# Later second layer and eight-step scales in the first edge stage, and longer lags in the sort, of a two-layer graph network

**Profile.** How to read it: one execution, slowest core, us unless ns; L and a number is a source line. 1 busy time by engine, 2 the same in 40 slices (tenths; PEclk the granted TensorE clock), 3 DMA queues, 4 the chain that set the end, 5 groups by cost and what they waited for, 6 DMA issues and landing times. The chain is left out here.

```text
span 6813.4 us, 115730 instructions
## 1 busy us (share of the span) xinstructions
PE 4582.3 (67%) x23637; PEld 3065.5 (45%) x23638; DVE 4315.9 (63%) x9695; ACT 2790.6 (41%) x11262; POOL 3891.1 (57%) x3928
## 2 busy tenths in 40 slices
PE   1444444443787777777787886765666565999998
PEld 1233323332676666666676754222222222455444
DVE  5555555555666666666666745665666665888888
ACT  2111111111565555556555633221222211877877
POOL 2555555555665555555555513655565554877877
PEclk9666666666798888888888955888888888989988
DMA  7222222222222222222222402322332226000000
GB/s 276 74 86 86 80 80 85 86 77 65 90 80 69 73 69 73 69 71 73 70 70 72 64 26 67 90 80 79 83 84 81 81 78 69 4 5 4 5 4 5
DMA packets 273623, 474.45 MB, mean 70 GB/s; under 512 B 94855, under 2 KB 177978, under 8 KB 273098
## 3 DMA queue, kind: packets, MB, share of 16 engines
q0 software_dynamic: 116224, 244.56, 14.1%
q1 hardware_dynamic: 144742, 188.90, 9.4%
q10 hardware_dynamic: 12132, 35.42, 1.3%
HBM read 375.78 MB, written 92.87 MB: 69 GB/s over the span
## 5 line engine op out<-in xcount | busy, mean ns | idle before, releaser
L1050 POOL DMA_INDIRECT e_u<-u_table,e_rec x932 | 948.8, 1018 | 918.2 <-DVE e_v L1234 680.6
L1650 PE MATMUL m_p_q<-m_q,m_onehot 128*128 128x512 f32 x1864 | 981.5, 680 | 590.4 <-DVE m_onehot L1674 436.4
L1618 POOL DMA_INDIRECT m_q<-x_table,m_rec x932 | 918.3, 985 | 635.9 <-issue 264.2
L700 POOL DMA_INDIRECT records<-b_stage,b_islot x832 | 823.9, 990 | 799.7 <-DVE b_islot L881 565.1
L1694 DVE TENSOR_TENSOR mix_sum<-mix_sum,m_p_q 128x512 f32 x932 | 638.0, 685 | 489.0 <-issue 250.9
L1650 PEld LDWEIGHTS m_p_q<-m_q,m_onehot 128*128 128x128 f32 x1864 | 390.7, 219 | 1180.5 <-issue 1146.7
L1634 ACT ACTIVATE m_q<-m_q,m_rec 128x160 f32<-128x160 f32 x932 | 322.5, 416 | 1243.6 <-DMA m_q<-x_table,m_rec 1112.6
L774 PE MATMUL b_p_all<-b_terms,b_onehot 128*128 128x49 bf16 x4992 | 317.9, 207 | 718.0 <-issue 646.4
L1968 ACT ACTIVATE f_prod<-f_p_u,f_agg 128x64 f32<-128x64 f32 x3136 | 683.4, 380 | 163.9 <-PE f_p_u L1879 148.8
L1192 ACT ACTIVATE e_h_t<-e_p_turn,gb 128x512 f32<-128x512 f32 x466 | 337.1, 773 | 778.2 <-remote 403.7
L845 DVE TENSOR_TENSOR b_sel<-b_p_all,b_masks 128x784 f32<-128x784 f32 x208 | 202.8, 975 | 703.4 <-remote 683.0
(11 more groups left out here) (297 smaller groups left out, 9826.7 us busy)
## 6 DMA issues: line engine op xcount, KB each, us to landing
b_line_b<-edge_lines SPq DMA_DIRECT2D x52, 1024.0 KB
records<-b_pad_rec ACTq DMA_DIRECT2D x1, 33984.0 KB, 92.5
e_rec<-records SPq DMA_DIRECT2D x59, 576.0 KB
m_rec<-records SPq DMA_DIRECT2D x59, 576.0 KB
b_features<-in_edge_attr_dram SPq DMA_DIRECT2D x207, 128.0 KB
e_u<-u_table,e_rec POOLq DMA_INDIRECT x932
m_q<-x_table,m_rec POOLq DMA_INDIRECT x932
records<-b_stage,b_islot POOLq DMA_INDIRECT x832
```

What stands on the lines that cost most here:

```text
L700: nc.gpsimd.indirect_dma_start(dram["rec"], bass.IndirectOffsetOnAxis(ap=islot[0:rows, r, j:j + 1], axis=0), stage[0:rows, r, j, :], None) ...
L1050: nc.gpsimd.indirect_dma_start(u[:, r, j, :], None, dram["u"], bass.IndirectOffsetOnAxis(ap=index[:, q, j, R_COL:R_COL + 1], axis=0)).then ...
L1618: nc.gpsimd.indirect_dma_start(q[:, r, j, 0:QROW], None, dram["x1"], bass.IndirectOffsetOnAxis(ap=index[:, g, j, R_COL:R_COL + 1], axis=0))\
L1650: nc.tensor.matmul(p_q[s.slot(SUMS) * T + j][:, :], onehot[:, s.slot(SUMS), j, :], q[:, r, j, Q_X:QEND], start=True, stop=True).then_inc(s ...
```

**Timings so far.**

| | us |
|---|---|
| median of 3 runs | 6750.06 |
| the runs | 6743.65, 6750.06, 6773.5 |
| the profiled execution | 6815.12 |
| its span | 6813.4 |
| sort, 157 to 1716 us of the span | 1559 |
| first edges, 1716 to 3960 | 2244 |
| first nodes, 3960 to 4226 | 266 |
| second edges, 4226 to 5770 | 1544 |
| second nodes, 5770 to 6813 | 1043 |

**Task.**

```python
logits = leaky_relu(concat(xn[col], xn[row]) @ w_att + b_att)
flow_in = concat(xn[col], edge_attr)                  # 128 + 64
def direction(mask, w1, b1, g1, be1, w2, b2, g2, be2):
    attn = masked_softmax(logits, mask)               # over all edges
    h = relu(layernorm((attn * flow_in) @ w1 + b1, g1, be1))   # 256 wide
    h = relu(layernorm(h @ w2 + b2, g2, be2))                  # 128 wide
    return segment_sum(where(mask, h, 0), row)
flow = concat(direction(row > col, ...), direction(row < col, ...))
x = layernorm(x + block(flow) + block(xn))            # per node
x = layernorm(x + second_layer(x, edges))             # gather, segment sum, tensor product
```

**Patch.** In first edges the second layer (second_product, node_sum, squares2, deviation2, invert2, norm2, shift2, relu2, the adds and both compares) gets one more step of lag; turn_v, relu1 and the first layer keep theirs. The scales are made for 8 steps (`SPAN`) at once, with twice the buffer. `relu1` no longer waits for the second product of two steps earlier.

In sort ACT's node work stands ahead of `tails`, whose lag goes from 1 to 2, `turn_x` on PE from 0 to 2, and `copy_xt`, `make_u`, `copy_u` and `store_u` follow later; ACT and PE have 24 straight steps instead of 16. The semaphores `scattered` are made by the caller.

Finally the formula for the number of groups loses a `+ STEP - 1` that was rounded up twice: 106250 + 98 x 127 over 128 is 927 whole groups, so `GROUPS` goes from 932 to 928, `STEPS` from 233 to 232 and `LOTS` from 59 to 58, in both edge stages.

```diff
-GROUPS = -(-((E + BINS * (P - 1)) // P + STEP - 1) // STEP) * STEP
+GROUPS = -(-((E + BINS * (P - 1)) // P) // STEP) * STEP
...
-def pipeline(eng, total, unroll, stages):
+def pipeline(eng, total, unroll, stages, lead=0):
...
-    lead = -(-(most + unroll) // unroll) * unroll
+    lead = max(lead, -(-(most + unroll) // unroll) * unroll)
...
-                pipeline(sp, CHUNKS, 8, [(0, load_line), (1, load_features), (5, store_u)])
+                pipeline(sp, CHUNKS, 8, [(0, load_line), (1, load_features), (7, store_u)])
...
-                pipeline(act, CHUNKS, 8, [(1, tails), (0, stage_x), (1, copy_xt), (4, copy_u)])
+                pipeline(act, CHUNKS, 8, [(0, stage_x), (3, copy_xt), (6, copy_u), (2, tails)], 24)
...
-                pipeline(pe, CHUNKS, 8, [(1, look_up), (0, turn_x), (2, lambda s: make_u(s, 0)), (3, lambda s: make_u(s, 1)),
-                                         (2, fold), (1, rank)])
+                pipeline(pe, CHUNKS, 8, [(1, look_up), (2, turn_x), (4, lambda s: make_u(s, 0)), (5, lambda s: make_u(s, 1)),
+                                         (2, fold), (1, rank)], 24)
...
-            pipeline(pool, STEPS, WINDOW, [(0, gather), (7, compare)])
+            pipeline(pool, STEPS, WINDOW, [(0, gather), (8, compare)])
...
-            pipeline(pe, STEPS, WINDOW, [(4, turn_ea), (8, second_product), (10, node_sum), (7, turn_v),
+            pipeline(pe, STEPS, WINDOW, [(4, turn_ea), (9, second_product), (11, node_sum), (7, turn_v),
                                          (4, first_product)])
...
-            def scale_lot(s):
-
-                if s.slot(LOT) == 0:
+            def scale_span(s):
+
+                if s.slot(SPAN) == 0:
                     r = s.slot(WINDOW)
-                    engine.wait_ge(turned_lot, s.turn(LOT, LOT, LOT))
-                    A.activation(rec[:, r:r + LOT, :, R_L].rearrange("p s t -> p (s t)"),
...
-                if s.trip is not None or s.at >= 2:
-                    engine.wait_ge(v2_in_psum, s.n(1, -1))
...
-            pipeline(act, STEPS, WINDOW, [(4, scale_lot), (8, relu1), (9, squares2), (9, deviation2), (4, copy_ea),
+            pipeline(act, STEPS, WINDOW, [(4, scale_span), (8, relu1), (10, squares2), (10, deviation2), (4, copy_ea),
                                           (5, squares1), (6, deviation1)])
...
-            pipeline(dve, STEPS, WINDOW, [(10, invert2), (3, turn_lot), (10, norm2), (6, variance1), (5, floor_lot),
-                                          (11, add0), (10, shift2), (11, add1), (5, join), (11, add2), (7, invert1),
-                                          (7, compare), (11, add3), (10, relu2), (7, norm1)])
+            pipeline(dve, STEPS, WINDOW, [(11, invert2), (3, turn_span), (11, norm2), (6, variance1), (5, floor_span),
+                                          (12, add0), (11, shift2), (12, add1), (5, join), (12, add2), (7, invert1),
+                                          (8, compare), (12, add3), (11, relu2), (7, norm1)])
```

More of the change, by code:

```diff
@@ L174, in build @@
         rec_in = [sem(f"rec_in{i}") for i in range(AHEAD)]
+        scattered = [sem(f"scattered{i}") for i in range(4)]
         rows_in = [sem(f"rows_in{i}") for i in range(AHEAD)]
@@ L181, in build @@
             first = lay_first_weights(nc, c)
-            spent = phase_sort(kit, first)
+            spent = phase_sort(kit, first, scattered)
             with ExitStack() as c2:
@@ L613, in phase_sort @@
         features_in = [sem(f"s_features_in{i}") for i in range(4)]
-        scattered = [sem(f"s_scattered{i}") for i in range(4)]
         found, masked, looked, ranked, folded = sem("s_found"), sem("s_masked"), sem("s_looked"), sem("s_ranked"), sem("s_folded")
@@ L982, in phase_first_edges @@
         WINDOW = HOLD * LOT
+        SPAN = 2 * LOT
+        assert WINDOW % SPAN == 0 and STEPS % SPAN == 0
         rec = sb("rec", [P, WINDOW, T, RW])
         index = rec[:, :, :, :].bitcast(I32)
-        turns, floors = sb("turns", [P, 2, LOT, T]), sb("floors", [P, 2, LOT, T])
+        turns, floors = sb("turns", [P, 2, SPAN, T]), sb("floors", [P, 2, SPAN, T])
         u = sb("u", [P, RING, T, H])
@@ L1070, in turn_ea @@
             def turn_ea(s):
-                engine.wait_ge(scales_ready, s.turn(LOT, LOT, LOT))
+                engine.wait_ge(scales_ready, s.turn(SPAN, SPAN, SPAN))
                 if s.trip is not None or s.at >= 1:
@@ L1137, in _ @@
             A = nc.scalar
-            def scale_lot(s):
-                if s.slot(LOT) == 0:
+            def scale_span(s):
+                if s.slot(SPAN) == 0:
                     r = s.slot(WINDOW)
-                    engine.wait_ge(turned_lot, s.turn(LOT, LOT, LOT))
-                    A.activation(rec[:, r:r + LOT, :, R_L].rearrange("p s t -> p (s t)"),
-                                 turns[:, s.slot(2 * LOT) // LOT, :, :].rearrange("p s t -> p (s t)"), ACT.Exp)\
-                        .then_inc(scales_ready, LOT)
+                    engine.wait_ge(turned_span, s.turn(SPAN, SPAN, SPAN))
+                    A.activation(rec[:, r:r + SPAN, :, R_L].rearrange("p s t -> p (s t)"),
+                                 turns[:, s.slot(2 * SPAN) // SPAN, :, :].rearrange("p s t -> p (s t)"), ACT.Exp)\
+                        .then_inc(scales_ready, SPAN)
             def copy_ea(s):
@@ L1219, in floor_lot @@
-            def floor_lot(s):
-                if s.slot(LOT) == 0:
+                    engine.wait_ge(rec_in[r // LOT + 1], s.turn(WINDOW, 16, 16))
+                    if s.trip is not None or s.at >= 2 * SPAN:
+                        engine.wait_ge(scales_ready, s.turn(SPAN, SPAN, -SPAN))
+                    V.tensor_tensor(turns[:, b, :, :], shift[:, bass.ds(s.n(T), SPAN * T)].rearrange("p (s t) -> p s t", t=T),
+                                    rec[:, r:r + SPAN, :, R_L], ALU.subtract).then_inc(offset, SPAN)
@@ L1222, in floor_lot, with floor_span @@
+                    engine.wait_ge(offset, s.turn(SPAN, SPAN, SPAN))
+                    V.tensor_scalar(turns[:, b, :, :], turns[:, b, :, :], R_MOST, None, ALU.min).then_inc(turned_span, SPAN)
+            def floor_span(s):
+                if s.slot(SPAN) == 0:
                     r = s.slot(WINDOW)
-                    engine.wait_ge(scales_ready, s.turn(LOT, LOT, LOT))
-                    V.scalar_tensor_tensor(out=floors[:, s.slot(2 * LOT) // LOT, :, :], in0=rec[:, r:r + LOT, :, R_L],
-                                           scalar=LN_EPS, in1=rec[:, r:r + LOT, :, R_L], op0=ALU.mult, op1=ALU.mult)\
-                        .then_inc(floors_ready, LOT)
+                    engine.wait_ge(scales_ready, s.turn(SPAN, SPAN, SPAN))
+                    V.scalar_tensor_tensor(out=floors[:, s.slot(2 * SPAN) // SPAN, :, :], in0=rec[:, r:r + SPAN, :, R_L],
+                                           scalar=LN_EPS, in1=rec[:, r:r + SPAN, :, R_L], op0=ALU.mult, op1=ALU.mult)\
+                        .then_inc(floors_ready, SPAN)
@@ L1239, in variance1 @@
                 engine.wait_ge(sq1_done, s.n(T, T))
-                engine.wait_ge(floors_ready, s.turn(LOT, LOT, LOT))
-                V.scalar_tensor_tensor(out=var[:, h, :], in0=sq[:, h, 0, :], scalar=1.0 / H, in1=floors[:, s.slot(2 * LOT) // LOT, s.slot(LOT), :],
+                engine.wait_ge(floors_ready, s.turn(SPAN, SPAN, SPAN))
+                V.scalar_tensor_tensor(out=var[:, h, :], in0=sq[:, h, 0, :], scalar=1.0 / H, in1=floors[:, s.slot(2 * SPAN) // SPAN, s.slot(SPAN), :],
                                        op0=ALU.mult, op1=ALU.add).then_inc(var1_ready, 1)
```

18 lines of the change are left out of this document (6 added, 12 removed).

**Outcome.** New time over old: 0.9666, so faster.

The changed kernel takes **6532 us** (median of 4 runs, 6518.5 to 6549.7) against 6759 us of the kernel before in the same comparison; the ratio is 0.9666, 95% interval 0.9628 to 0.9704. The forecast was 6540 us.

A forecast was written before the change was run, and what follows sets the result against it. It took a loop of waits to bound the kernel, no engine being full. Terms of -183, -11, -15 and two of 0 gave -209 us, taken from 6750: 6541, rounded to 6540 us, range 6400 to 6700.

The forecast's parts named there:

- Part 1: First edges: second layer a step later removes PE's wait of up to 3 us per step; -183 and -11 us.
- the 3.56 us matmuls: First edges: 16 matmuls behind PE's idle 2.99 us ran at the lower clock level, 3.56 us against 2.05.
- 183 + 11 = 194 us: First edges: forecast savings, 183 us in the loop part and 11 us in the mostly straight part ahead of it.
- the mean step: First edges' loop: mean of 16 steps, 15 of 8.31 us and one of 13.7, 8.65, taken as 8.7 us.
- the 6.4 us of stall: First edges: PE idles 2.77 + 3.63 us once per turn of the hardware loop, unchanged by the change.
- The loop of 8.31 us: First edges: POOL - PE - DVE loop, 4.99 + 1.28 + 1.23 + 0.81 us, sets the step after the change.
- the hold: PE's results reach other engines late while POOL issues indirect DMAs, mostly about a microsecond after its last one.
- PE's wait for relu2: First edges: PE waits ahead of node_sum for relu2, up to 0.7 us, inside the slack of 1.3 us.
- Part 2: First edges: scales for eight steps spare ACT 77 us of table loads but gain 0 us, bounds 0 and -77.
- Part 3: Both edge stages: one step fewer in each, 8.7 and 6.6 us, -15 us, called certain.
- Part 4: Sort: new order and lags and 24 straight steps gain 0 us, bounds -115 and +20.
- the rivals, 2: First edges: POOL holds nothing back, PE's work and the branch bound, step 7.7 us, 6348 us total; chance 0.08.

The follow-up runs named there:

- lag_only: Kernel before with the corrected group count, first edges' second layer a step later and relu1's wait on the second product dropped; 6514.4 us, ratio 0.9620.
- count_only: Kernel before with the corrected number of groups alone, 232 steps for 233 in both edge stages; 6745.8 us, ratio 0.9956.
- lead_only: Kernel before with the corrected group count and, in sort, only 24 straight steps for 16 on ACT and PE; 6695.1 us, ratio 0.9878.
- ring8: Changed kernel with a ring of eight steps for the gathered rows instead of four; 6443.1 us, ratio 0.9508.
- scales_only: Kernel before with the corrected group count and scales for eight steps, old lags and sort; 6777.6 us, ratio 1.0015.
- split_and_paced: Changed kernel with POOL's compare amid each step's gathers in first edges, and sort's scatters also waiting for PE's look-up five chunks later; 6287.3 us, ratio 0.9302.
- two_dmas_first: Changed kernel, POOL gathering only groups 0 and 1 of a step, then four additions in place of the other two DMAs; 6437.2 us, ratio 0.9504.
- ticks: Changed kernel with POOL work between scatters and between gathers; in first edges also relu2 ahead of join and PE's loop over 32 steps; 6161.2 us, ratio 0.8961.

**Why the prediction came out right, point by point.**

**Part 1, the wait and its cause: right.** PE's wait at second_product went from 286.5 us to 10 us, and lag_only shows that the lines of the lag do it. The granted clock rose as the prediction's reason for the 3.56 us matmuls wanted.

**Its size: short by some 40 us, and nearly all of that is the branch.** Summed were 183 + 11 = 194 us; lag_only against count_only has 236 us in the profiles and 0.0336 of the time before, 228 us, in the runs. The term that was mis-sized is the mean step, 8.7 for a measured 8.44: ordinary steps came in at 8.2, and at the branch the 6.4 us of stall were taken as fixed ("nothing in the change shortens this"), while 2.4 us were left of them (in lag_only, whose sort is the old one, as well: one stall of 2.47 us). The stall's second part comes and goes with the code around it, and no step of mine asked that. Against lead_only, which has lost it too, the lag is worth 210 us in the profiles and 0.0258 of the time before, 175 us, in the runs: the 194 us for the wait itself were about right.

**The loop of 8.31 us: the number held, the reason by half.** The steps came to 8.2 us, and 157 of 175 first products are held. But ring8 shows that the ring of the gathered rows was a limit that one edit removes, and the trace that the hold begins only about 2 us into a group and is no fixed window. I had also written that PE's wait for relu2 costs up to 0.7 us; it is 1.33 us, part of the twin chain. And `relu1`, said to wait till 1.2 us behind the group, starts at 2821.03 in the rows above, 1.2 us before its end.

**Part 2, the scales: right in their stage, not in the sum.** 0 us in first edges, in scales_only and in after against lag_only (1961 and 1959 us). The 32 us that scales_only costs have no place I can show.

**Part 3, the count:** 15 us forecast, 15 to 45 measured, so the forecast is at the low end of what the runs allow.

**Part 4, the sort: right for the sort, blind behind it.** Its length did not change: 1527 to 1535 us in ten kernels with either version, so that the 1552 us of the profiled execution of before (1559 by the bounds of the earlier trace rows) were that execution's own. That the 24 straight steps cost nothing per step was so in the sort, but they are worth 50 us elsewhere in a kernel whose branch stalls twice. In the changed kernel the lag had taken the second stall already.

**The total** agrees better than its terms, and that is luck. The lag's lines gave some 40 us more than forecast, and the changed kernel with all its parts stands 0.0046, 31 us, above lag_only, which has only the count and the lag. Even this loss is not clear: the intervals of the two (0.9591 to 0.9648, 0.9628 to 0.9704) overlap at their edges. Of the rivals, 2 is wrong in its reason but near in its number once the hold is avoided: POOL does hold results, but the mean step of split_and_paced is 7.8 us, where the rival had 7.7.

**What to carry to other kernels.**

When one engine waits for another whose work was long done, look at what a third engine does in that time: here PE's semaphores came late when GpSimd issued indirect DMAs for more than about 2 us on end. Put work of GpSimd's own between its DMAs, or a small piece for nothing: it cost the sort 1.1 us of GpSimd per chunk and gained 1.0 us of time. And compare a part's gain with a kernel in which only the amount of code ahead is changed, before its order is given the credit.

**What the runs showed of the hardware.**

- While GpSimd issues indirect DMAs in a row, increments of PE are held. In the kernel before, work that ended in the first microsecond of a group of four was seen at once (55 of 55 second products), work that ended in its fifth was seen 1.01 us behind its last DMA (50 first products), and work that ended more than 0.5 us behind the group at once (90 of 90). In between the kernels differ, and in the changed kernel 75 of 97 sets of transposes from the third microsecond were seen before the group was over.
- Runs of two DMAs (2.5 us) held none of 180 first products in two_dmas_first; in ticks, with runs of two as well, 160 of 178 sets of transposes were late, by 0.44 us on average.
- After 5.7 us of a run of scatters PE itself got one small matmul through per 1.4 to 2.1 us. A break of 0.56 us after every second DMA removed this in the sort, one of 0.25 us only lessened it.
- At the branch of the hardware loop of first edges PE stalls twice in before, count_only and scales_only, for 1.3 to 3.4 and 2.0 to 4.3 us at most turns, and once in all the others, for 1.4 to 3.6 us. More code ahead was worth 0.8% of the run in lead_only; 26 us of that stand in first edges, the rest was not placed.
- Stages with the same code differ from kernel to kernel: second nodes 1061 to 1131 us, second edges, with no edit, 1506 to 1545 us. What decides it was not found.
